# Moving the low halves of a two-part mix from GpSimd to VectorE in a fused attention and routing kernel, with the engines' orders rewritten around them

## The chip, the cores and the metric

The kernel runs on one NeuronCore of one Trainium2 chip. The metric is the time of one execution in microseconds (us). The kernel before takes 3154.09 us, the median of 3 runs (3149.05 to 3154.86).

## What is computed

The input x is 2 sequences of 8192 tokens with 512 features, in fp32. The reference applies two layers, each as x + layernorm(layer(layernorm(x))).

- The first layer mixes each normalised token with the one before it, `m * x + (1 - m) * x_shift`, with four vectors m, and projects the four mixes with 512 x 512 weights to v, k, r and g. A running sum over the tokens, `acc = decay * acc + k * v`, gives `wkv = acc + u * k * v`; then `r * wkv` is normalised within each of 16 heads of 32 features, multiplied by sigmoid(g) and projected with Wo.
- The second layer scores each token against 64 signatures and 8 clusters, sends the scores through a calibration curve of 7 segments, takes the best cluster and in it the best tile, computes a small spline network (a hidden layer of 128 with gelu, two tanh outputs, a table of 16 knots per tile) and adds the chosen tile's direction times the result; a layer norm with gamma and beta follows.

## The kernel before, in words

**Steps.** The 16384 tokens are 32 blocks of 512 (two sequences by 16 blocks, taken alternately). One step of the loop does work of four blocks at once: for block a (the next one) its input statistics, its transposition and the mixes of V and K (`do_mix`); for block s the four projections V, K, R, GATE in that order (`do_proj`); for block h (the one before) the head norm, the output projection, the residual and the scores (`do_norm`); for block e (two before) the routing, the spline network and the final norm (`do_end`). `schedule` writes the first four and the last steps out and loops over the rest.

**Two halves.** Projections run in a reduced form of fp32 in which one operand is kept as a rounded part and a remainder. A mix of 512 tokens by 512 features is made by VectorE (`mix_chunk`, L1221, four chunks into `raw_mix`, two to a buffer), its high half is copied by ScalarE (`high_part`, L605, 128x1024 each, two to a mix), and its low half is the difference (`low_part`: GpSimd at L480, VectorE at L1228, two to a mix). A projection of one 128-feature chunk (`project`, L955 to L957) is 12 matmuls of 128x512: weight high by mix high, weight high by mix low, weight low by mix high, for four chunks. Before the change GpSimd makes the low halves of V, K and GATE and VectorE those of R.

**Orders.** Each engine has a `body` in which the order of its instructions is written out by hand; an engine works strictly in that order, and semaphores tie the engines together. The buffers `raw_mix`, `mix_hi` and `mix_lo` are shared between mixes, so a later mix waits until the low half of the earlier one is made.

The names that the steps touch:
- TensorE: `center_chunk` (L978, takes the heads' means off), `sum_group` (L915, the heads' sums of squares, run between matmuls of a projection), the transposition of the one-hot rows (L1045), the table rows (L1057), `directions_group` (L992), the transposition of the heads' reciprocal roots (L1072) and `spread_chunk` (L985, which spreads them over features), `turn_groups` (L909, input), the output projection (L1106 to L1116), `turn_rows` (L1008, transposes the normalised rows), the scores (L1131) and the hidden layer (L1135).
- VectorE: `tile_scores` (L1359), `curve_link` (15 dependent small instructions), `chosen` (L1372), `gate_centered` (L1261), `head_variance` (L1272), `magnitude` (L1388 and after), `directed` (L1400), `key_times_value` (L1234), `decayed_sum` (L1243, L1246), `head_halves` (L1278), `normalise` (L1268), `low_heads` (L1288), `receive` (L1254), `affine` (L1406, L1410), `delta` (L1206), `residual` (L1296), `scores` (L1352).
- ScalarE: `square_heads` (L649), `values` (L632), `stats_sums` and `stats_squares` (L549, L561), the copies ohT (L736) and tS (L744), `squares_out`, `squares_first` and `squares_end` (L577, L580), each closed by a small instruction (L588), `normalise_first` (L687), `turned_rows` (L694), `gates` (L640), and the exponentials (L703, L835).
- GpSimd: the reciprocal root of the heads' variances as a power (L493), small roots (`root`, L462) and shifts (L467) for the norms, the low halves (L480) and the last addition of the result (`finish`, L486).
- SyncE issues every DMA: weights stream back into three shared slots in each step as earlier projections free them.

The waits that tie them at the places the change touches: `project` waits before its first chunks for the mix's low half (`lo_done`); `project(s, V, m)` for the gates of the step before, `project(s, K, m)` for `values`, `project(s, R, m)` for `key_times_value`, `project(s, GATE, m)` for `receive`. `center_chunk` 2 and 3 wait for `gate_centered` 0 and 1. `spread_chunk` 2 and 3 wait for `normalise` 0 and 1. `turn_rows` waits for `normalise_first`, whose scale comes from a root on GpSimd, whose input is the squares of the rows that `residual` writes.

Of the kernel before, what the change touches and what calls it, by code (L numbers as in the profile page):

```python
# [12 lines left out]
C = D // P  # L13
G = 4
# [89 lines left out]
def build(nc, x, w_proj, w_out, sig_raw, comp_w1, comp_w2, table, directions, vecs, comp_b1,  # L104
          rows, bias_out, bias_comp, consts, spread_rows, w_stream, out):
    ctx = ExitStack()
    with ctx:
# [337 lines left out]
        def _(pool):  # L445
# [43 lines left out]
            def body(s, do_mix, do_proj, do_norm, do_end):  # L489
# [9 lines left out]
                if do_proj:  # L499
                    low_part(s, GATE, 0)  # L500
                    low_part(s, GATE, 1)
# [15 lines left out]
                if do_mix:  # L517
                    low_part(a, V, 0)
# [3 lines left out]
                if do_mix:  # L522
                    low_part(a, V, 1)
                    low_part(a, K, 0)
                    low_part(a, K, 1)

# [8 lines left out]
        def _(act):  # L535
# [160 lines left out]
            def body(s, do_mix, do_proj, do_norm, do_end):  # L696
# [4 lines left out]
                if do_end:  # L701
                    act.wait_ge(routed, GATE_LINKS * e.n + CLUSTER_LINKS)
                    act.activation(ex[1][:], sel[:], ACT.Exp).then_inc(ex_done, 1)  # L703
                if do_proj:
                    values(s, 0)
# [8 lines left out]
                if do_norm:  # L714
                    square_heads(h, 2)
                    square_heads(h, 3)
# [6 lines left out]
                if do_proj:  # L723
                    values(s, 2)
                if do_mix:
# [5 lines left out]
                if do_end:  # L731

                    act.wait_ge(ohT_ps, e.n + 1)
                    if e.least >= 1:
                        act.wait_ge(dirs_ps, G * e.n)
                    act.activation(ohT[:], turn_ps[0][:], ACT.Copy).then_inc(ohT_done, 1)  # L736
                if do_proj:
                    high_part(s, R, 1)
                if do_end:
                    act.wait_ge(tables_ps, e.n + 1)  # L740
                    if e.least >= 1:
# [3 lines left out]
                                   ACT.Copy).then_inc(tS_done, 1)  # L745
                if do_mix:
# [58 lines left out]
                if do_mix:  # L805
                    high_part(a, V, 0)
                if do_norm:
# [3 lines left out]
                if do_mix:  # L811
                    high_part(a, V, 1)
# [8 lines left out]
                if do_norm:  # L821
                    turned_rows(h, 0)
                    normalise_first(h, 1, e if do_end else None)
                if do_proj:
# [73 lines left out]
        def _(pe):  # L898
# [112 lines left out]
            def body(s, do_mix, do_proj, do_norm, do_end):  # L1011
# [7 lines left out]
                if do_proj:  # L1019
                    project(s, V, 0)  # L1020
                if do_end:
# [6 lines left out]
                if do_proj:  # L1028
                    project(s, V, 1)
                if do_norm:  # L1030
                    center_chunk(h, 2)
                    center_chunk(h, 3)
                for p in range(2):
                    if do_proj and do_norm:
                        project(s, V, 2 + p, h, (2 * p, 2 * p + 1))
                    elif do_proj:
                        project(s, V, 2 + p)
# [547 lines left out]
```

## Time and profile before

| what | value |
|---|---|
| runs before: median (lowest to highest) | 3154.09 us (3149.05 to 3154.86) |
| the profiled execution: time, span | 3150.17 us, 3148.4 us |
| mean granted TensorE clock | 0.904 of full speed |
| busy: TensorE, VectorE, ScalarE, GpSimd | 89%, 70%, 58%, 42% of the span |
| HBM traffic | 120 GB/s over the span |

The span runs from the first to the last instruction. An engine is busy while an instruction of its own executes; waiting on a semaphore is not busy. Matmuls are pipelined, so their durations overlap: what one costs is read from start to start. The granted clock is the rate at which TensorE may run, 1.00 being 2.4 GHz and 0.50 being 1.2 GHz.

### The profile page before, as it was taken

What the parts mean: (1) busy time and instruction counts of PE and PEld (TensorE: products, weight loads), DVE (VectorE), ACT (ScalarE), POOL (GpSimd) and SP (SyncE); (2) the same over time, 40 slices, a digit from 0 to 9 for tenths busy, and PEclk for the clock granted to TensorE, in tenths of its full rate; (3) what the DMA queues carried; (4) which work ended last, traced back from release to release, by engine and by line L of the source; (5) the groups of instructions that cost most, each with busy time, mean ns of one, the idle gap of its engine ahead of it and who ended that gap; (6) DMA issues with size and microseconds to landing.
All of it is one profiled execution on the core that took longest, in us unless ns stands there. A gap on an engine that the chain in (4) does not pass through costs nothing.

```text
span 3148.4 us, 40610 instructions
## 1 busy us (share of the span) xinstructions
PE 2803.8 (89%) x12356; PEld 2200.2 (70%) x12356; DVE 2195.6 (70%) x3809; ACT 1831.1 (58%) x3735; POOL 1308.7 (42%) x812
## 2 busy tenths in 40 slices
PE   6799889989889898889898899898898988898984
PEld 5577677767677777677676777676777776776763
DVE  6676777766778666777667777667786667776664
ACT  5465655556565556565556555565655565655444
POOL 2344354443453443444443544434534434444432
PEclk9899889898899898899898898988998988998986
DMA  7333333333343333342333333333433333423310
GB/s 260 127 120 121 121 134 132 110 120 108 121 145 108 119 121 111 129 142 98 121 120 121 133 131 110 120 108 121 145 107 120 121 111 129 144 96 121 107 67 27
DMA packets 93642, 380.11 MB, mean 121 GB/s; under 512 B 7058, under 2 KB 7698, under 8 KB 60948
## 3 DMA queue, kind: packets, MB, share of 16 engines
q1 hardware_dynamic: 93460, 378.41, 35.1%
q14 instruction: 157, 1.29, 0.1%
q8 instruction: 25, 0.41, 0.1%
HBM read 336.44 MB, written 41.94 MB: 120 GB/s over the span
## 4 chain that ended last, share of the span: by engine, by line
PE 27%; DVE 25%; issue 22%; POOL 19%; ACT 6%; DMA 0%; DVEq 0%; POOLq 0%; ACTq 0%; SPq 0%
POOL head_rs L493 11%; DVE raw_mix L1221 8%; POOL mix_lo L480 5%; PE proj_ps L955 4%; PE proj_ps L956 4%; PE proj_ps L957 4%; PE head_ps L1131 4%; DVE acc L1243 4%; PE turn_ps L1135 3%; ACT junk L580 3%; DVE xf L1406 2%; PE head_ps L978 2%; DVE xf L1410 2%; DVE tg L1268 2%; PE turn_ps L915 2%
## 5 line engine op out<-in xcount | busy, mean ns | idle before, releaser
L955 PE MATMUL proj_ps<-mix_hi,w_slot 128*128 128x512 f32 x2048 | 882.8, 431 | 11.0 <-POOL mix_lo L480 10.3
L956 PE MATMUL proj_ps<-mix_lo,w_slot 128*128 128x512 f32 x2048 | 822.7, 402 | 0.0
L957 PE MATMUL proj_ps<-mix_hi,w_slot 128*128 128x512 f32 x2048 | 816.2, 399 | 0.0
L1221 DVE SCALAR_TENSOR_TENSOR raw_mix<-dx,vec,xnT 128x512 f32<-128x512 f32 x512 | 482.2, 983 | 318.0 <-POOL mix_lo L480 313.3
L493 POOL TENSOR_TENSOR head_rs<-head_ve,mhalf 128x64 f32<-128x64 f32 x32 | 351.3, 10979 | 808.0 <-DVE head_ve L1272 808.0
L480 POOL TENSOR_TENSOR mix_lo<-raw_mix,mix_hi 128x1024 fp32r<-128x1024 f32 x192 | 456.5, 2385 | 209.1 <-ACT mix_hi L605 209.1
L955 PEld LDWEIGHTS proj_ps<-mix_hi,w_slot 128*128 128x128 f32 x2048 | 395.7, 193 | 103.8 <-issue 25.8
L957 PEld LDWEIGHTS proj_ps<-mix_hi,w_slot 128*128 128x128 f32 x2048 | 393.1, 192 | 95.6
L956 PEld LDWEIGHTS proj_ps<-mix_lo,w_slot 128*128 128x128 f32 x2048 | 395.5, 193 | 90.3 <-issue 15.1
L605 ACT ACTIVATE mix_hi<-raw_mix 128x1024 fp32r<-128x1024 f32 x256 | 266.1, 1052 | 141.0 <-DVE raw_mix L1221 134.5
L486 POOL TENSOR_TENSOR x<-x,xf 128x512 f32<-128x512 f32 x128 | 223.4, 1765 | 136.0 <-ACT xf L659 136.0
L1131 PEld LDWEIGHTS head_ps<-sigT,xfT 128*128 128x128 f32 x1024 | 215.8, 324 | 0.0
L1131 PE MATMUL head_ps<-sigT,xfT 128*128 128x72 f32 x1024 | 215.6, 409 | 0.0
L1243 DVE TENSOR_TENSOR_SCAN acc<-decay,carry,va 128x512 f32<-128x512 f32 x128 | 192.9, 1507 | 0.0
L632 ACT ACTIVATE va<-proj_ps,vec 128x512 f32<-128x512 f32 x128 | 87.8, 686 | 173.8 <-PE proj_ps L957 170.3
L1135 PE MATMUL turn_ps<-xfT,w1T 128*128 128x512 f32 x256 | 179.9, 867 | 0.0
L1410 DVE SCALAR_TENSOR_TENSOR xf<-xf,row 128x512 f32<-128x512 f32 x128 | 179.7, 1440 | 0.0
L915 PEld LDWEIGHTS turn_ps<-cst,sq 128*128 128x128 f32 x1024 | 153.0, 191 | 22.9 <-ACT sq L649 0.5
L985 PE MATMUL head_ps<-rsT,spreader 128*128 128x512 f32 x128 | 59.7, 510 | 121.2 <-DVE tg L1268 117.5
L580 ACT ACTIVATE junk<-x,kept_mean 128x512 bf16<-128x512 f32 x128 | 92.4, 722 | 126.8 <-DVE x L1296 124.7
L1008 PE MATMUL turn_ps<-cst,xf 128*128 128x128 f32 x256 | 61.4, 418 | 113.0 <-ACT xf L687 112.9
L1352 DVE TENSOR_SCALAR sc<-head_ps,neg_it 128x288 f32<-128x288 f32 x32 | 16.6, 518 | 205.7 <-PE head_ps L1131 205.7
(184 smaller groups left out, 5161.2 us busy)
## 6 DMA issues: line engine op xcount, KB each, us to landing
w_slot<-w_stream SPq DMA_DIRECT2D x250, 1024.0 KB, 5.0
xa<-x SPq DMA_DIRECT2D x32, 1024.0 KB, 5.5
x<-x SPq DMA_DIRECT2D x32, 1024.0 KB, 5.3
out<-x SPq DMA_DIRECT2D x32, 1024.0 KB, 10.5
w_stream<-w_slot SPq DMA_DIRECT2D x2, 2048.0 KB, 9.5
w_plain<-w_proj SPq DMA_DIRECT2D x3, 1024.0 KB, 7.2
w_stream<-o_hi SPq DMA_DIRECT2D x2, 1024.0 KB, 4.5
w_stream<-o_lo SPq DMA_DIRECT2D x2, 1024.0 KB, 4.7
```

The costliest lines, as they stand in the source:

```text
L480: pool.tensor_tensor(mix_lo[q % 2][:, cs, :], raw_mix[p][:], mix_hi[q % 2][:, cs, :].bitcast(F32), ALU.subtract).then_inc(lo_done[q], 1)
L486: pool.tensor_tensor(x1[s.u][:, g, :], x1[s.u][:, g, :], xf[:, g, :], ALU.add).then_inc(fin_done, 1)
L493: pool.tensor_tensor(head_rs[:].rearrange("p g h -> p (g h)"), head_ve[:], mhalf[:], ALU.pow).then_inc(head_rs_done, 1)
L605: act.activation(mix_hi[q % 2][:, cs, :], raw_mix[p][:], ACT.Copy).then_inc(hi_done[q], 1)
L955: pe.matmul(proj_ps[m][:], weight[:, m, 0, cols], hi, start=(c == 0), stop=False)
L956: pe.matmul(proj_ps[m][:], weight[:, m, 0, cols], lo, start=False, stop=False)
L957: last = pe.matmul(proj_ps[m][:], weight[:, m, 1, cols], hi, start=False, stop=(c == C - 1))
L1131: last = pe.matmul(head_ps[1][:, g * COLS:g * COLS + COLS], xfT[:, c, g * P:g * P + P], sigT[:, c, :], start=(c == 0), stop=(c == C - 1))
L1135: last = pe.matmul(turn_ps[0][:], w1T[:, c, :], xfT[:, c, :], start=(c == 0), stop=(c == C - 1))
L1221: dve.scalar_tensor_tensor(raw_mix[c // 2][:, c % 2, :], dx[:, c, :], vec[:, VEC_MV + q, c:c + 1], xnT[:, c, 0:T], ALU.mult, ALU.add).then ...
L1243: dve.tensor_tensor_scan(acc[:, m % 2, :], decay[:, m:m + 1].to_broadcast([P, T]), va[:, m, :], carry[s.u][:, m:m + 1], ALU.mult, ALU.add) ...
L1410: dve.scalar_tensor_tensor(xf[:, g, :], xf[:, g, :], 1.0, row[:, ROW_BETA:ROW_BETA + D], ALU.mult, ALU.add, accum_out=z_sum[:, g:g + 1]).t ...
```

## The change

All low halves of the mixes but those of the very first block's V and K are made by VectorE, in this order in a step: K's at its head, R's, GATE's, and V's for the next block at its end. Around them the orders of ScalarE, TensorE, VectorE and GpSimd are rewritten. The diff, cut:

```diff
@@ GpSimd body @@
-                if do_proj:
-                    low_part(s, GATE, 0)
-                    low_part(s, GATE, 1)
...
-                if do_mix:
-                    low_part(a, V, 0)
...
-                if do_mix:
-                    low_part(a, V, 1)
-                    low_part(a, K, 0)
-                    low_part(a, K, 1)
@@ ScalarE body @@
                     act.activation(ex[1][:], sel[:], ACT.Exp).then_inc(ex_done, 1)
+                if do_norm:
+                    square_heads(h, 2)
+                    square_heads(h, 3)
                 if do_proj:
                     values(s, 0)
...
                 if do_norm:
-                    square_heads(h, 2)
-                    square_heads(h, 3)
...
                     values(s, 2)
-                if do_mix:
-                    stats_mean(a)
-                    stats_squares(a, 0)
-                if do_proj:
-                    values(s, 3)
-                    high_part(s, R, 0)
                 if do_end:
...
                     act.activation(ohT[:], turn_ps[0][:], ACT.Copy).then_inc(ohT_done, 1)
-                if do_proj:
-                    high_part(s, R, 1)
+                if do_mix:
+                    stats_mean(a)
+                    stats_squares(a, 0)
+                if do_proj:
+                    values(s, 3)
+                    high_part(s, R, 0)
                 if do_end:
...
                                    ACT.Copy).then_inc(tS_done, 1)
+                if do_proj:
+                    high_part(s, R, 1)
@@
                     squares_out(h, 2)
-                if do_mix:
-                    high_part(a, V, 0)
-                if do_norm:
                     squares_first(h, 0)
                     squares_out(h, 3)
                     close_squares("b", h, 1)
-                if do_mix:
-                    high_part(a, V, 1)
@@
                     turned_rows(h, 0)
                     normalise_first(h, 1, e if do_end else None)
+                if do_mix:
+                    high_part(a, V, 0)
+                    high_part(a, V, 1)
                 if do_proj:
                     gates(s, 3)
@@ TensorE body @@
                     project(s, V, 0)
+                if do_norm:
+                    center_chunk(h, 2)
+                    center_chunk(h, 3)
                 if do_end:
...
-                if do_proj:
-                    project(s, V, 1)
-                if do_norm:
-                    center_chunk(h, 2)
-                    center_chunk(h, 3)
                 for p in range(2):
                     if do_proj and do_norm:
-                        project(s, V, 2 + p, h, (2 * p, 2 * p + 1))
+                        project(s, V, 1 + p, h, (2 * p, 2 * p + 1))
...
                     last.then_inc(ohT_ps, 1)
                 if do_proj:
-                    project(s, K, 0)
+                    project(s, V, 3)
...
                     last.then_inc(tables_ps, 1)
                 if do_proj:
-                    project(s, K, 1)
+                    project(s, K, 0)
                 if do_end:
                     directions_group(e, 0)
                     directions_group(e, 1)
+                if do_proj:
+                    project(s, K, 1)
@@ VectorE body @@
                     tile_scores(e)
+                if do_norm:
+                    gate_centered(h, 0)
+                    gate_centered(h, 1)
+                if do_proj and s.least >= 1:
+                    low_part(s, K, 0)
+                    low_part(s, K, 1)
                 for k in range(CURVE_LINKS):
-                    if do_norm and k in (0, 4, 7, 11):
-                        gate_centered(h, {0: 0, 4: 1, 7: 2, 11: 3}[k])
+                    if do_norm and k in (5, 9):
+                        gate_centered(h, {5: 2, 9: 3}[k])
...
-                    for c in range(3):
+                    for c in range(C):
                         mix_chunk(s, R, c)
                 if do_norm:
                     head_variance(h)
-                if do_proj:
-                    mix_chunk(s, R, 3)
+                if do_end:
+                    magnitude(e)
+                if do_proj:
                     low_part(s, R, 0)
                     low_part(s, R, 1)
                 if do_end:
-                    magnitude(e)
-                if do_proj:
+                    directed(e, 0)
+                if do_proj:
+                    key_times_value(s, 0)
                     mix_chunk(s, GATE, 0)
                     mix_chunk(s, GATE, 1)
-                if do_end:
-                    directed(e, 0)
-                if do_proj:
-                    key_times_value(s, 0)
                     key_times_value(s, 1)
-                    mix_chunk(s, GATE, 2)
...
                     key_times_value(s, 3)
+                    mix_chunk(s, GATE, 2)
                     mix_chunk(s, GATE, 3)
-                if do_end:
-                    affine(e, 0)
                 if do_norm:
                     normalise(h, 0)
                     normalise(h, 1)
                 if do_proj:
-                    decayed_sum(s, 1)
-                if do_end:
-                    directed(e, 1)
+                    low_part(s, GATE, 0)
+                    low_part(s, GATE, 1)
+                if do_end:
+                    affine(e, 0)
                 if do_norm:
                     normalise(h, 2)
                     normalise(h, 3)
+                if do_end:
+                    directed(e, 1)
+                if do_norm:
                     low_heads(h, 0)
                     low_heads(h, 1)
                 if do_proj:
                     receive(s, 0)
-                    decayed_sum(s, 2)
...
                     affine(e, 1)
                 if do_proj:
-                    decayed_sum(s, 3)
+                    decayed_sum(s, 1)
+                    decayed_sum(s, 2)
+                if s.least == 0:
+                    split_out()
+                if do_norm:
+                    residual(h, 0)
+                if do_proj:
                     receive(s, 1)
                     receive(s, 2)
+                    decayed_sum(s, 3)
                     receive(s, 3)
-                if s.least == 0:
-                    split_out()
+                if do_norm:
+                    residual(h, 1)
                 if do_mix:
                     delta(a)
                     for c in range(C):
                         mix_chunk(a, V, c)
-                if do_norm:
-                    residual(h, 0)
-                if do_mix:
-                    mix_chunk(a, K, 0)
-                    mix_chunk(a, K, 1)
-                if do_norm:
-                    residual(h, 1)
-                if do_mix:
-                    mix_chunk(a, K, 2)
-                    mix_chunk(a, K, 3)
+                    low_part(a, V, 0)
+                    low_part(a, V, 1)
+                    for c in range(C):
+                        mix_chunk(a, K, c)
```

## Rows read from the trace of the kernel before

**Rows 1.** Waits of all engines: us in total, times, longest us

```profile
DVE raw_mix L1221 <- POOL mix_lo L480: 313.3, 62, 7.4
...
PE head_ps L985 <- DVE tg L1268: 117.5, 31, 3.9
...
PE turn_ps L1008 <- ACT xf L687: 112.9, 31, 3.8
```

**Rows 2.** Windows, one step: busy us of each engine, clock, DMA share, GB/s

```profile
2002.75:2098.30 95.55, 87.48 (x387) 68.75 (x387) 67.70 (x119) 56.77 (x116) 40.78 (x25) 0.91 0.36 121
```

**Rows 3.** Windows of 4 us, the same columns

```profile
176.00:180.00 4.00, 1.96 (x12) 1.24 (x11) 0.10 (x1) 3.97 (x10) 3.20 (x3) 1.00 0.28 110
...
2044.00:2048.00 4.00, 2.99 (x7) 2.20 (x8) 3.96 (x8) 3.02 (x8) 0.00 (x0) 0.70 0.28 117
...
2084.00:2088.00 4.00, 3.92 (x19) 3.92 (x20) 1.42 (x2) 3.74 (x7) 1.43 (x2) 0.50 0.63 237
```

**Rows 4.** Chain of work, whole span: start us, us, what

```profile
180.17 3.53 PE head_ps L1131 x32
183.69 3.48 PE turn_ps L1135 x8
206.69 11.00 POOL head_rs L493
...
2181.66 6.74 PE head_ps L1131 x32
2188.39 5.53 PE turn_ps L1135 x8
...
2978.00 11.01 POOL head_rs L493
```

**Rows 5.** Chain of work, one step, the same columns

```profile
2007.28 0.12 PE turn_ps L1023 x2
...
2047.09 0.43 PE proj_ps L955
...
2054.48 0.24 PE proj_ps L955
...
2057.29 0.45 PE turn_ps L909 x4
...
2071.59 0.83 ACT junk L580 x2
...
2081.86 0.70 POOL rs_c L462
```

**Rows 6.** Timeline of GpSimd: start us, us, engine, line, operation

```profile
2022.27 10.99 POOL L493 TENSOR_TENSOR head_rs<-head_ve,mhalf 128x64 f32<-128x64 f32 x1 [25.50 <-DVE head_ve L1272]
...
2036.60 2.41 POOL L480 TENSOR_TENSOR mix_lo<-raw_mix,mix_hi 128x1024 fp32r<-128x1024 f32 x1 [0.94 <-ACT mix_hi L605]
2040.72 2.37 POOL L480 TENSOR_TENSOR mix_lo<-raw_mix,mix_hi 128x1024 fp32r<-128x1024 f32 x1 [1.72 <-ACT mix_hi L605]
```

**Rows 7.** Timeline of VectorE, the same columns

```profile
2004.42 0.68 DVE L1261 SCALAR_TENSOR_TENSOR tg<-tg,head_ps 128x512 f32<-128x512 f32 x1
...
2016.39 2.07 DVE L1221 SCALAR_TENSOR_TENSOR raw_mix<-dx,vec,xnT 128x512 f32<-128x512 f32 x3
...
2024.72 1.23 DVE L1228 TENSOR_TENSOR mix_lo<-raw_mix,mix_hi 128x1024 fp32r<-128x1024 f32 x1 [0.21 <-ACT mix_hi L605]
...
2037.03 2.52 DVE L1221 SCALAR_TENSOR_TENSOR raw_mix<-dx,vec,xnT 128x512 f32<-128x512 f32 x1
...
2040.80 2.84 DVE L1410 SCALAR_TENSOR_TENSOR xf<-xf,row 128x512 f32<-128x512 f32 x1
2043.56 0.68 DVE L1410 SCALAR_TENSOR_TENSOR xf<-xf,row 128x512 f32<-128x512 f32 x1
```

**Rows 8.** Groups by line: busy us, mean ns, idle before

```profile
L605 ACT ACTIVATE mix_hi<-raw_mix 128x1024 fp32r<-128x1024 f32 x256 | 266.1, 1052 | 141.0 <-DVE raw_mix L1221 134.5 <-PE proj_ps L957 4.8 <-ACT junk L577 1.7
...
L687 ACT ACTIVATE xf<-x,nb_c,rs_c 128x512 f32<-128x512 f32 x128 | 96.7, 807 | 0.3 <-POOL nb_c L467 0.2
```

More of the change, by code:

```diff
@@ L724, in body @@
                     values(s, 2)
+                if do_end:
+                    act.wait_ge(ohT_ps, e.n + 1)
+                    if e.least >= 1:
+                        act.wait_ge(dirs_ps, G * e.n)
+                    act.activation(ohT[:], turn_ps[0][:], ACT.Copy).then_inc(ohT_done, 1)
                 if do_mix:
@@ L731, in body @@
                 if do_end:
[L733 to L736, printed above, removed]
-                if do_proj:
-                    high_part(s, R, 1)
-                if do_end:
                     act.wait_ge(tables_ps, e.n + 1)
@@ L1027, in body @@
                     last.then_inc(comp_ps, 1)
-                if do_proj:
-                    project(s, V, 1)
-                if do_norm:
-                    center_chunk(h, 2)
-                    center_chunk(h, 3)
                 for p in range(2):
                     if do_proj and do_norm:
-                        project(s, V, 2 + p, h, (2 * p, 2 * p + 1))
+                        project(s, V, 1 + p, h, (2 * p, 2 * p + 1))
                     elif do_proj:
-                        project(s, V, 2 + p)
+                        project(s, V, 1 + p)
                     elif do_norm:
@@ L1428, in body @@
                     head_variance(h)
-                if do_proj:
-                    mix_chunk(s, R, 3)
-                    low_part(s, R, 0)
-                    low_part(s, R, 1)
                 if do_end:
@@ L1435, in body @@
                 if do_proj:
-                    mix_chunk(s, GATE, 0)
-                    mix_chunk(s, GATE, 1)
+                    low_part(s, R, 0)
+                    low_part(s, R, 1)
                 if do_end:
@@ L1441, in body @@
                     key_times_value(s, 0)
+                    mix_chunk(s, GATE, 0)
+                    mix_chunk(s, GATE, 1)
                     key_times_value(s, 1)
-                    mix_chunk(s, GATE, 2)
                 if do_norm:
@@ L1458, in body @@
                 if do_proj:
-                    decayed_sum(s, 1)
+                    low_part(s, GATE, 0)
[3 more added lines that the diff above has]
+                if do_norm:
+                    normalise(h, 2)
+                    normalise(h, 3)
                 if do_end:
@@ L1462, in body @@
                 if do_norm:
-                    normalise(h, 2)
-                    normalise(h, 3)
                     low_heads(h, 0)
```

## The prediction

> **What bounds the kernel now.** I read the waits of TensorE first. It loses time at two places, once each in nearly every step: at the third spread_chunk (L985), which waits for VectorE's normalise, 117.5 us over 31 waits, and at turn_rows (L1008), which waits for ScalarE's normalise_first, 112.9 us over 31 [rows 1]. That is 3.8 and 3.6 us a step. Next came the windows: one step takes 95.55 us, of which TensorE is busy 87.48, VectorE 67.70, ScalarE 56.77 and GpSimd 40.78, at a mean granted clock of 0.91 [rows 2]. So no engine is full, and TensorE is nearest to it. The short windows tell the rest: behind the first wait the clock is 0.70 over 4 us, behind the second 0.50, that is the lower level, 1.2 GHz [rows 3]. What this costs can be read off: the scores (L1131) take 6.74 us and the hidden layer (L1135) 5.53, where the same work early in the run, at the full clock, took 3.53 and 3.48 [rows 4]; and a matmul behind the first wait takes 0.43, where a projection at the full clock does its twelve in 2.81 (2054.48 to 2057.29), 0.234 each [rows 5].
>
> The timelines show why normalise is late. While GpSimd subtracts the low halves of GATE (2.41 and 2.37 us, [rows 6]), VectorE's mix takes 2.52 us where three together take 2.07 otherwise, and its affine 2.84 where the next takes 0.68 [rows 7]. Each ends when GpSimd's ends or just after. That is 1.8 + 2.2 = 4.0 us in front of normalise, as long as the wait. The second wait ends a chain: residual(h, 1) stands on VectorE behind two mixes of K, which wait for GpSimd's low half of V (313.3 us in 62 waits, [rows 1]).
>
> **The change, term by term.** Sums are per step, against the step of 95.55 us.
>
> *Six low halves leave GpSimd and come to VectorE.* GpSimd loses six of about 2.4 us [rows 6], 14.3 in all, off the path as such. VectorE gains six of 1.23, the time of R's low half there now [rows 7], 7.4 in all, and loses the 4.0 of stretching: 67.7 + 3.4 = 71 us in a step of 80 or more. VectorE stays under TensorE, so only order decides.
>
> *First wait.* After K's last projection TensorE has the transposes, R 0 (2.81) and two spread matmuls, over 3.5 us; VectorE has one key_times_value and two mixes, about 0.69 each (2.07 for three, [rows 7]), and then normalise 0 and 1, which now stand ahead of low halves and affine. They finish within R 1's next 2.81 us. The wait goes: -3.9. Its slow clock goes with it: five matmuls at 0.43 for 0.23 are 1.0, and the four spread and direction matmuls between, some 0.7 by the same ratio: -1.7.
>
> *Second wait.* I count from the end of the output projection (W). squares_out(3) and its close end 1.15 later, the root on GpSimd 0.70 more [rows 5], now with nothing but small work ahead of it. Residual 1 follows receive 3, by my count at W + 2.1, and takes two of 0.69, to 3.5; two squares at 0.85 (0.83 to the second's start, [rows 5]) and a close reach 5.5, root and shift 6.5. ScalarE is by then held by gates 2 and turned_rows 0, whose input TensorE gives at W + 6.7, and comes to normalise_first 1 at W + 7.9; two of 0.807 [rows 8] end at 9.4. TensorE arrives at W + 9.5 (three projections of 2.81 and one group of transposes, 1.1). The wait goes, with 0.1 us to spare at the end but 1.4 at residual: -4.0 with the small one at the first rows. The clock stays up: scores -3.2, hidden -2.05, transposes about -0.6: -5.85.
>
> *High halves of V behind turned_rows 0* put two ScalarE instructions of 1.05 [rows 8] and gates 3 ahead of turned_rows 1, for which the scores' third group waits: +0.45, between 0 (rows turned early) and 2.1 (both halves in the way).
>
> *Chunks 2 and 3 centred one projection sooner.* Today gate_centered 0 starts at 2004.42 and so ends 2.25 us before the end of V 0, at 2007.28 [rows 5, 7], which is where center_chunk 2 now needs it. Of this cover the faster hidden layer takes 2.05, and 1.4 more goes because K's mixes, behind V's low halves, end some 1.0 after the scores, and a high half of 1.05 then precedes the first exponential: a new wait of 1.2, between 0 and 3.
>
> *Magnitude ahead of R's low halves.* VectorE stands some 4 us for tS, idle that is not needed elsewhere; behind it lie 23 instructions of 0.67 to 0.69, four of 1.23 and some 4 us of small ones, 24.5 to receive 0, for which GATE 0 waits. TensorE, from the matmuls that tS is copied from, has eight projections of 2.81 and some 3 of small groups, 25.5, and the copy comes 1.5 after those (a high half stands ahead of it): 1.5 + 24.5 - 25.5 is a wait of 0.5, between 0 and 2.
>
> *At nothing:* values 0 behind the squares of chunks 2 and 3 (four more us of ScalarE's queue, K 0 needs them over 10 us later); one-hot transposes ahead of V 3 (VectorE is through chosen 2 us before); K's low halves at the head of the step (done some 12 us before K 0); residual 0 ahead of receive 1 to 3 (its root follows the output's second group by 2.1, residual and receive 2.1 more, GATE 1 comes 6.1 after that group). Without these covers, each microsecond costs 29. SP's order is as it was: R's weights are released by V 1 and V 3, the latter 1.3 us later and needed over 10 us after it. No transfer is added.
>
> *A rule that speaks against it.* R's low half ran at 1.23 us on VectorE from 2024.72, inside GpSimd's power of 10.99 us from 2022.27 [rows 6, 7]: that power holds nothing up, while subtractions on GpSimd do. The Trainium skill (SBUF — State Buffer, Who interferes with whom) says that a VectorE instruction with two SBUF inputs and a GpSimd instruction that reads SBUF exclude each other for the whole instruction. By that rule the power too would hold every subtraction on VectorE, and the time would be rival B's; the row says otherwise.
>
> **Sum:** 95.55 - 3.9 - 1.7 - 4.0 - 5.85 + 0.45 + 1.2 + 0.5 = 82.25, so 13.3 a step. From the power at 206.69 to that at 2978.00 [rows 4] lie 29 full steps of 95.56; 29 x 13.3 = 386. The first steps and the drained last ones I leave as they are. The profiled execution is 3150.17, its span 3148.4; the median of the runs shown is 3154.09, 3.9 more. 3150.2 - 386 + 3.9 = **2768 us**.
>
> **Rivals.** *A, the second wait stays.* The chain to the last normalise_first has 0.1 us at its end; a stretch of VectorE by the final adds on GpSimd, which stay, could make it over 3 late, and then wait and slow clock stay as they are. Then 4.0 and 5.85 are not won, and 0.45 not lost: 13.3 - 9.4 = 3.9 a step, 113 in all, 3041. Against it: 1.4 us of slack at the residual, and the early window that idles 2.04 us and keeps a clock of 1.00 [rows 3], with scores at 3.53 behind it [rows 4]: lateness short of that size costs itself alone. Chance 0.13.
> *B, the power holds VectorE.* Magnitude and all behind it would start at the power's end, 6.6 us later by my count, and GATE 0 with them: 29 x 6.6 = 191, so 2959. The row at 2024.72 speaks against it. 0.04.
> *C, slower: the clock.* In place of two long waits stand three or four short ones, at GATE 0, in the scores and at center_chunk 2. If the clock fell in the scores and stayed at its lower level through hidden, V 0, V 1 and V 2, some 24 us of work would take twice as long: 82.3 + 24 = 106, or 3154 + 29 x 10.7 = 3464. It decides from 13.3 us of work at half the rate on. For it: the lower level holds through 12 us of scores and hidden now. Against it: the 2.04 us that left the clock up [rows 3]. 0.04.
> *D, no change.* The waits move: VectorE, 3.4 fuller, runs late everywhere, and what the two waits give, new ones at GATE 0 and center_chunk 2 take, about 13 a step: 3154. For it speaks that VectorE now carries all low halves in the row that feeds K, R and GATE; against it that it keeps some 10 us idle. 0.03.
> The forecast itself has 0.76.
>
> **Numbers.** Without any of the new waits the gain is 15.45 a step, 448 in all, 2706; some 20 more may come from the first and last steps, 2685. With the new waits at their upper ends (2.1 + 3 + 2 for 2.15) it is 5 less a step, 2913. With B the range reaches 2960, and A, C and D, 2 in 10, are left out. The forecast's own likely part is 2700 to 2840. A measurement of this kernel tells about 0.2%, 6 us, from no change. Faster: the forecast, A and B, 0.93; same: D, 0.03; slower: C, 0.04.
>
> **What would show it.** Right: no wait over 2 us at L985 and L1008; scores near 3.5 and hidden near 3.5 us; a mean clock near 1.00; powers 82 us apart; low halves at about 1.2 on VectorE; mix and affine unstretched between K 3 and normalise; a new wait near 1 us at L978. Wrong, if L1008 still waits over 3 us with a clock of 0.5 behind it (A), if VectorE's low halves last up to 11 us beside the power (B), or if the clock is low where no long wait precedes it (C).

## The result, and the profile after

The changed kernel takes 2820.18 us (median of 4 runs, 2815.24 to 2822.74); the kernel before, beside it, 3151.57 (4 runs, 3148.74 to 3154.86). The ratio is 0.8946, 95% interval 0.8929 to 0.8964: faster by 331 us, where 386 were forecast. The time lies in the forecast's range and in its own likely part, 52 us above the point.

The profiled execution takes 2815.24 us, its span 2813.4. Line numbers from TensorE's code on are 11 lower than before (ScalarE's are 10 lower): `center_chunk` is L967, `spread_chunk` L974, `turn_rows` L997, the scores L1120, the hidden layer L1124, `mix_chunk` L1210, VectorE's low half L1217, `gate_centered` L1250, `tile_scores` L1348.

From the waits (us in total, times, longest us) of the kernel after:

```profile
PE head_ps L967 <- DVE tg L1250: 74.1, 31, 4.3
...
DVE prod L1348 <- issue: 35.3, 12, 3.1
...
PE proj_ps L944 <- DVE va L1243: 9.4, 2, 8.4
...
PE turn_ps L997 <- ACT xf L677: 3.2, 1, 3.2
...
DVE raw_mix L1210 <- POOL mix_lo L480: 2.3, 1, 2.3
...
PE head_ps L974 <- DVE tg L1257: 0.4, 1, 0.4
```

Both waits of [rows 1] are gone: `spread_chunk` has waited once, for 0.4 us, and `turn_rows` once in the drained steps. The 313.3 us that VectorE's mixes stood for GpSimd's low halves are 2.3. GATE 0 waits only at the run's start. A wait is there that was not: the third `center_chunk`, 31 times, 74.1 us. The row with "issue" is explained below.

From the page of the kernel after, busy time and groups of instructions (busy us, mean ns, idle before); the last row is the same group of mixes in the kernel before:

```profile
PE 2632.1 (94%) x12356; PEld 2086.2 (74%) x12356; DVE 2219.2 (79%) x3997; ACT 1828.7 (65%) x3735; POOL 851.8 (30%) x624
...
L1210 DVE SCALAR_TENSOR_TENSOR raw_mix<-dx,vec,xnT 128x512 f32<-128x512 f32 x512 | 354.8, 751 | 5.9 <-POOL mix_lo L480 2.3
L1217 DVE TENSOR_TENSOR mix_lo<-raw_mix,mix_hi 128x1024 fp32r<-128x1024 f32 x252 | 297.2, 1221 | 47.4 <-ACT mix_hi L595 46.4
...
L1221 DVE SCALAR_TENSOR_TENSOR raw_mix<-dx,vec,xnT 128x512 f32<-128x512 f32 x512 | 482.2, 983 | 318.0 <-POOL mix_lo L480 313.3
```

A low half takes 1.22 us on VectorE, and a mix is down from 0.98 to 0.75, so nothing stretches the mixes any more. TensorE is busy for 94% of the span.

Then the steps, cut from one power of the heads to the next as in [rows 2] (us; busy us of TensorE, its loads, VectorE, ScalarE, GpSimd; clock, DMA share, GB/s), three steps of the kernel after:

```profile
878.92:959.55 80.63, 79.25 (x389) 63.08 (x388) 68.68 (x124) 56.51 (x117) 26.27 (x19) 1.00 0.42 143
1802.30:1896.06 93.76, 89.57 (x389) 71.06 (x388) 68.66 (x124) 56.51 (x117) 26.53 (x20) 0.87 0.36 124
1896.06:1976.67 80.61, 79.24 (x389) 63.08 (x388) 68.66 (x124) 56.46 (x117) 26.29 (x19) 1.00 0.41 143
```

Before, each of the 29 full steps took 95.56 us. Now they are of two kinds. Seventeen take 80.79 on the mean; all but two of them are within 0.2 of 80.6 and at a clock of 1.00, and those two (82.16 and 82.17, at 0.98) each follow a step of over 93. I call the seventeen short. Twelve, every second one except at the two ends of the run, take 85.05 to 94.31, mean 89.31; I call them long. Together that is 29 steps of 84.31. VectorE's work is the same in both kinds (68.66). The long ones have more TensorE time, since their clock is lower (0.87 in the row shown).

From the timeline of TensorE in the kernel after, one long step (scores at 1857.46) and the next short one:

```profile
1857.46 3.73 PE L1120 MATMUL head_ps<-sigT,xfT 128*128 128x72 f32 x32
1861.03 3.65 PE L1124 MATMUL turn_ps<-xfT,w1T 128*128 128x512 f32 x8
...
1873.23 3.75 PE L967 MATMUL head_ps<-va,cst 128*128 128x512 f32 x4 [4.06 <-DVE tg L1250]
...
1879.34 0.63 PE L945 MATMUL proj_ps<-mix_lo,w_slot 128*128 128x512 f32 x1
...
1894.70 0.63 PE L946 MATMUL proj_ps<-mix_hi,w_slot 128*128 128x512 f32 x1
...
1896.27 0.39 PE L945 MATMUL proj_ps<-mix_lo,w_slot 128*128 128x512 f32 x1
...
1964.18 1.96 PE L967 MATMUL head_ps<-va,cst 128*128 128x512 f32 x4 [1.24 <-DVE tg L1250]
```

Scores and hidden layer run in 3.57 and about 3.5 us from start to start, as at the full clock in [rows 4], and nothing waits between them. The difference comes behind V 0: the third `center_chunk` stands for 4.06 us in the long step and for 1.24 in the short one. Behind the 4.06 a matmul takes 0.63 where it takes 0.39 at the full clock, all through V 1 and V 2 to 1895. In windows of 4 us the granted clock is 0.50, the lower level of 1.2 GHz, from 1872 to 1892, some 20 us, and 1.00 again from 1896 (two of these windows, the columns as above):

```profile
1884.00:1888.00 4.00, 4.00 (x15) 3.48 (x14) 1.31 (x2) 0.96 (x3) 0.00 (x0) 0.50 0.13 23
...
1896.00:1900.00 4.00, 4.00 (x22) 3.34 (x21) 0.00 (x0) 3.44 (x9) 3.94 (x1) 1.00 0.06 8
```

Behind the 1.24 nothing is slower.

What VectorE does meanwhile shows in its timeline in the kernel after:

```profile
1868.19 0.19 DVE L1333 TENSOR_TENSOR hot<-cst,first 128x32 f32<-128x32 f32 x1
1871.25 0.79 DVE L1348 TENSOR_TENSOR prod<-sc,hot 128x64 f32<-128x64 f32 x4 [2.87 <-issue]
1872.07 0.42 DVE L1352 TENSOR_REDUCE sel<-prod 128x32 f32<-128x256 f32 x1
1872.40 1.27 DVE L1250 SCALAR_TENSOR_TENSOR tg<-tg,head_ps 128x512 f32<-128x512 f32 x2
...
1961.92 0.19 DVE L1333 TENSOR_TENSOR hot<-cst,first 128x32 f32<-128x32 f32 x1
1962.15 0.84 DVE L1348 TENSOR_TENSOR prod<-sc,hot 128x64 f32<-128x64 f32 x4
```

Between the last instruction of one step's body (`hot`) and the first of the next (`tile_scores`) VectorE stands for 2.87 us, with no semaphore of another engine to wait for; one step later there is no gap. The loop over the steps writes two steps out per turn. It has 13 turns and so jumps back 12 times, and the waits list 12 such stands, 35.3 us in all. Right behind `tile_scores`, the first work after the jump, stands `gate_centered`, for which the third `center_chunk` waits.

The stand is not new. The waits of the kernel before hold it, in a row that my prediction did not read. VectorE's timeline in [rows 7] is from a step without the jump; the second row here is from the step after it:

```profile
DVE prod L1359 <- issue: 35.7, 12, 3.1
...
2101.62 0.84 DVE L1359 TENSOR_TENSOR prod<-sc,hot 128x64 f32<-128x64 f32 x4 [3.05 <-issue]
```

There `gate_centered` 0 had to be done only behind V 1, one projection of 2.81 later; no TensorE wait came of it.

### The profile page after: what moved, and what is told of

Same layout as the page of the kernel before. It is cut to its first block, busy times and chain, and to the rows that moved or that the text cites. A ratio compares the mean times of both kernels' runs of the same rounds, so it can differ in the third digit from the quotient of the medians.

```text
span 2813.4 us, 40644 instructions
## 1 busy us (share of the span) xinstructions
PE 2632.1 (94%) x12356; PEld 2086.2 (74%) x12356; DVE 2219.2 (79%) x3997; ACT 1828.7 (65%) x3735; POOL 851.8 (30%) x624
## 4 chain that ended last, share of the span: by engine, by line
PE 64%; DVE 21%; issue 8%; ACT 5%; POOL 1%; DVEq 0%; DMA 0%; ACTq 0%; SPq 0%; POOLq 0%
PE proj_ps L944 14%; PE proj_ps L946 12%; PE proj_ps L945 12%; PE turn_ps L904 4%; DVE raw_mix L1210 3%; PE head_ps L967 3%; DVE mix_lo L1217 3%; PE turn_ps L1104 2%; PE turn_ps L1105 2%; DVE tg L1257 2%; PE head_ps L1103 2%; PE head_ps L1104 2%; PE head_ps L1105 2%; PE turn_ps L1103 2%; DVE xf L1395 2%
## 5 line engine op out<-in xcount | busy, mean ns | idle before, releaser
L1210 DVE SCALAR_TENSOR_TENSOR raw_mix<-dx,vec,xnT 128x512 f32<-128x512 f32 x512 | 354.8, 751 | 5.9 <-POOL mix_lo L480 2.3
L1217 DVE TENSOR_TENSOR mix_lo<-raw_mix,mix_hi 128x1024 fp32r<-128x1024 f32 x252 | 297.2, 1221 | 47.4 <-ACT mix_hi L595 46.4
L967 PE MATMUL head_ps<-va,cst 128*128 128x512 f32 x256 | 140.3, 675 | 85.5 <-DVE tg L1250 74.1
L486 POOL TENSOR_TENSOR x<-x,xf 128x512 f32<-128x512 f32 x128 | 196.2, 1553 | 64.9 <-ACT xf L649 64.5
L462 POOL TENSOR_TENSOR rs_e<-ve_e,mhalf 128x2 f32<-128x2 f32 x64 | 60.0, 938 | 462.7 <-ACT ve_e L578 462.7
L967 PEld LDWEIGHTS head_ps<-va,cst 128*128 128x128 f32 x256 | 49.9, 206 | 148.9 <-issue 148.8
L639 ACT ACTIVATE sq<-head_ps 128x512 f32<-128x512 f32 x128 | 75.3, 598 | 115.8 <-PE head_ps L967 100.7
L904 PE MATMUL turn_ps<-cst,sq 128*128 128x16 f32 x1024 | 146.5, 259 | 0.0
L567 ACT ACTIVATE junk<-xf 128x512 bf16<-128x512 f32 x128 | 80.6, 629 | 67.5 <-DVE xf L1389 63.4
L1399 DVE SCALAR_TENSOR_TENSOR xf<-xf,row 128x512 f32<-128x512 f32 x128 | 123.3, 1002 | 0.0
```

The lines of the kernel that those rows point to most:

```text
L486: pool.tensor_tensor(x1[s.u][:, g, :], x1[s.u][:, g, :], xf[:, g, :], ALU.add).then_inc(fin_done, 1)
L904: return pe.matmul(turn_ps[1][:, col:col + H], sq[:, m, g * P:g * P + P], cst[:, CST_HEADVAR + m * H:CST_HEADVAR + m * H + H], start=(m == ...
L967: pe.matmul(head_ps[m % 2][:], center, va[:, m, :], start=True, stop=True).then_inc(centered, 1)
L1210: dve.scalar_tensor_tensor(raw_mix[c // 2][:, c % 2, :], dx[:, c, :], vec[:, VEC_MV + q, c:c + 1], xnT[:, c, 0:T], ALU.mult, ALU.add).then ...
L1217: dve.tensor_tensor(mix_lo[q % 2][:, cs, :], raw_mix[p][:], mix_hi[q % 2][:, cs, :].bitcast(F32), ALU.subtract).then_inc(lo_done[q], 1)
L1399: dve.scalar_tensor_tensor(xf[:, g, :], xf[:, g, :], 1.0, row[:, ROW_BETA:ROW_BETA + D], ALU.mult, ALU.add, accum_out=z_sum[:, g:g + 1]).t ...
```

## The experiments

All runs have the kernel before beside them on the same chip, 3148.76 us in the first four and 3149.68 in the others (medians of 7). Steps are cut between the same powers. Line numbers shift with each edit: `center_chunk` is L989 in the turned loop; the tile names in the rows (`tg`, `xf`, `va`, `onehot`) stay the same.

### The loop's end put where VectorE waits anyway

The theory: VectorE's stand at the jump makes the long steps. The rival: the clock falls by itself behind the short wait. The edit keeps VectorE's order of instructions and only moves the point at which its loop jumps back, to behind `head_variance`, ahead of the wait for tS:

```diff
-            def body(s, do_mix, do_proj, do_norm, do_end):
+            def head(s, do_mix, do_proj, do_norm, do_end):
...
                 if do_norm:
                     head_variance(h)
+
+            def tail(s, do_mix, do_proj, do_norm, do_end):
...
+            head(Step(2, 0, 4), *full)
+            with eng.Fori(2, BLOCKS - 1) as j:
+                tail(Step(j, 0, 4), *full)
+                head(Step(j, 1, 5), *full)
+                tail(Step(j, 1, 5), *full)
+                head(Step(j + 1, 0, 6), *full)
```

> The changed kernel with VectorE's loop cut at another place: the loop's end falls between head_variance and magnitude, where VectorE waits some 5 us for tS anyway; the order of its instructions is the same. Loop theory: every second step VectorE stands 2.9 us between curve_link's last instruction and tile_scores, at the loop's end, and that is what makes the wait at center_chunk 2 (L967) 4.2 us instead of 1.2 in those steps and lets the clock fall behind it. Then all steps take about 80.6 us, powers are 80.6 apart, the wait is 1.1 to 1.3 in each, the clock near 1.00, and the time is 2820 - 29 x (84.3 - 80.6) = 2713 us. Clock theory: the clock falls of itself every other step, from the several short waits, and the long wait is only its company. Then steps still alternate between 80.6 and 85 to 94, and the time stays at 2800 to 2830.

Measured: 2707.62 us (2705.47 to 2710.46), 0.8598 of before (0.8584 to 0.8613), 113 us less than the changed kernel. From its waits:

```profile
DVE hp L1399 <- ACT tS L755: 158.6, 32, 5.1
...
PE head_ps L989 <- DVE tg L1272: 39.7, 31, 2.5
```

Two of its steps by windows, the columns as above:

```profile
1409.31:1489.87 80.56, 79.18 (x389) 63.08 (x388) 68.63 (x124) 56.42 (x117) 25.82 (x19) 1.00 0.41 144
1489.87:1570.38 80.51, 79.13 (x389) 63.02 (x388) 68.69 (x124) 56.47 (x117) 25.51 (x20) 1.00 0.42 144
```

All 29 steps take 80.47 to 80.66 us at a clock of 1.00, and no stand of VectorE's with "issue" is left in the waits. The jump now falls into the wait for tS, which is 5.1 at the longest, where the kernel after has 5.08 with no jump there: the stand costs nothing. The third `center_chunk` waits 1.28 a time. The theory holds and the rival falls: no long step was the clock's own doing.

### The two centrings put later, loop as it was

```diff
                     project(s, V, 0)
-                if do_norm:
-                    center_chunk(h, 2)
-                    center_chunk(h, 3)
...
                         project(s, V, 1 + p)
...
+                    if do_norm and p == 0:
+                        center_chunk(h, 2)
+                        center_chunk(h, 3)
```

> The changed kernel with chunks 2 and 3 centred one projection later again (behind V 1 and its sums, ahead of V 2); all else as in the change. Loop theory: center_chunk 2 comes 5.5 us later on TensorE, which covers gate_centered even in the steps with VectorE's 2.9 us stand at the loop's end. The wait at L967 goes in all steps, the clock stays near 1.00, V 2 waits some 0.2 for the squares of chunk 3, steps take 79.4 to 79.8 us, and the time is 2820 - 29 x 4.7 = 2684 us (2670 to 2700), less than with the turned loop. Clock theory: the short waits that are left (0.2 in V 2) are fewer, the clock falls less often: 2700 to 2790. If centring early was of use elsewhere (variance sooner), the time is not below 2820.

Measured: 2713.47 us (2712.29 to 2714.89), 0.8615 (0.8601 to 0.863). The wait at `center_chunk` is gone and so are the long steps (80.07 to 81.65), although VectorE still stands 12 times. But 29 us of the expected gain are missing. The time lies in the range that I gave the clock theory, but the steps do not bear that theory out: their clock is 0.98 to 1.00. From its waits, and from VectorE's timeline in one of its steps:

```profile
PE turn_ps L1032 <- DVE onehot L1361: 36.2, 32, 6.4
DVE prod L1348 <- issue: 34.6, 12, 3.0
...
1081.81 0.69 DVE L1250 SCALAR_TENSOR_TENSOR tg<-tg,head_ps 128x512 f32<-128x512 f32 x1 [1.93 <-ACT sq L639]
```

The transposition of the one-hot rows waits now. With chunks 2 and 3 centred later, ScalarE's squares come later, and with them `gate_centered` 2 and 3, which stand between VectorE's curve links (VectorE waits 1.93 us for the squares in the step shown); the one-hot rows stand behind those.

### Both together, and a place between

`center_chunk` 2 and 3 in the same late place, but with the loop of the first experiment:

> The turned loop with chunks 2 and 3 centred behind V 1, as in the run with the later centring. Theory: that run's steps alternated between 80.08 and 81 to 81.7 us because VectorE's 2.9 us stand at the loop's end made the one-hot rows late (L1032 waited 1 us a step on average); with the turned loop all steps take 80.1, and the time is 2707.6 - 29 x 0.45 = 2694 us (2688 to 2702). If something else made the one-hot rows late, steps still alternate, and the time is 2705 to 2715.

Measured: 2697.22 us (2695.64 to 2697.48), 0.8565 (0.8551 to 0.858): the time is as expected, the reason only in part. The wait for the one-hot rows is still 29.6 us in 32, where it was 36.2, so most of it belongs to the late place and not to the jump; with the jump moved the kernel takes 16 us less. Then the place between, only the ten small matmuls of the spline output later:

```diff
                     project(s, V, 0)
-                if do_norm:
-                    center_chunk(h, 2)
-                    center_chunk(h, 3)
...
                     last.then_inc(comp_ps, 1)
+                if do_norm:
+                    center_chunk(h, 2)
+                    center_chunk(h, 3)
                 for p in range(2):
```

> The turned loop with chunks 2 and 3 centred one small group later, behind the two-column matmuls (L1015, L1017) instead of ahead of them. Theory: what is left of the new wait is 1.2 us in every step because gate_centered 0 ends that much after V 0; the small group takes 0.9 to 1.0 and fills it. The wait falls to 0.2 to 0.3, steps from 80.54 to 79.6, and the time to 2707.6 - 29 x 0.9 = 2681 us (2675 to 2695). Rival: VectorE or ScalarE sets the step by then, the wait moves on to the squares in V 1 and V 2 or to the one-hot rows, and the time is 2700 to 2710.

Measured: 2674.67 us (2672.1 to 2674.95), 0.8494 (0.848 to 0.8508): the fastest version, 145 us below the changed kernel and just under the expected range. The wait at `center_chunk` in its list:

```profile
PE head_ps L989 <- DVE tg L1272: 7.5, 27, 1.5
```

Two of its steps by windows:

```profile
1391.02:1470.67 79.65, 79.30 (x388) 63.40 (x387) 68.64 (x124) 56.47 (x117) 25.82 (x20) 1.00 0.42 146
1470.67:1549.94 79.27, 78.89 (x386) 63.03 (x385) 68.64 (x124) 56.35 (x117) 25.51 (x19) 1.00 0.42 146
```

The wait of 1.28 is 0.28 a time, and the one-hot rows are in time. TensorE is busy for all but 0.4 us of a step at the full clock, so little is left to win by removing waits.

### One part alone in the kernel before: GATE's low halves

Is the first wait of [rows 1] made by GpSimd stretching VectorE? GATE's low halves go to VectorE, behind `normalise` 1, and nothing else changes:

```diff
-                if do_proj:
-                    low_part(s, GATE, 0)
-                    low_part(s, GATE, 1)
@@ VectorE body @@
                     normalise(h, 1)
                 if do_proj:
+                    low_part(s, GATE, 0)
+                    low_part(s, GATE, 1)
```

> The kernel before with one part of the change: GATE's two low halves on VectorE, behind normalise 1. Theory: GpSimd's two subtractions were what stretched VectorE's mix (2.52) and affine (2.84) ahead of normalise. Then mix and affine take about 0.7, the first wait (L985, 3.8 us a step) goes with the slow clock behind it, 5.6 a step, and the second stays: 3152 - 29 x 5.5 = 2992 us (2980 to 3020). Rival: it was the order (affine and decayed_sum ahead of normalise) that made the wait: it stays at 2 us or more, and the time is 3090 to 3150.

Measured: 3001.06 us (2982.94 to 3026.2), 0.9528 (0.9464 to 0.9592). From its waits:

```profile
PE turn_ps L1005 <- ACT xf L684: 77.0, 31, 3.8
PE head_ps L1005 <- ACT xf L684: 73.6, 30, 2.5
...
PE proj_ps L952 <- DVE va L1251: 38.6, 30, 2.1
```

And `affine` in the groups by line (busy us, mean ns, idle before):

```profile
L1407 DVE SCALAR_TENSOR_TENSOR xf<-xf,row 128x512 f32<-128x512 f32 x128 | 83.8, 690 | 0.0
```

`spread_chunk` no longer waits, and `affine` takes 0.69 on the mean, where it took 1.44. A step takes 90.51 on the mean, 5.05 less than before; the prediction's two terms for this wait make 5.6. The second wait stays, as expected; that it grows at the first rows (`head_ps`, 73.6 us against 11.2 before) and that a smaller one comes at GATE 0 was not expected. The four runs lie further apart than elsewhere: in the profiled one the steps take 87.75 to 94.12 us, at clocks of 0.98 to 0.91.

### The other part alone: the residuals ahead of the mixes

```diff
@@ GpSimd body @@
-                if do_mix:
-                    low_part(a, V, 0)
...
                 if do_mix:
+                    low_part(a, V, 0)
                     low_part(a, V, 1)
@@ ScalarE body @@
                     normalise_first(h, 1, e if do_end else None)
+                if do_mix:
+                    high_part(a, V, 0)
+                    high_part(a, V, 1)
@@ VectorE body @@
+                if do_norm:
+                    residual(h, 0)
...
                     receive(s, 3)
...
+                if do_norm:
+                    residual(h, 1)
                 if do_mix:
                     delta(a)
```

(The two later calls of `residual`, behind V's mixes and among K's, are taken out.)

> The kernel before with another part of the change alone: residuals ahead of receive and of the mixes on VectorE, and with them V's high halves behind normalise_first 1 on ScalarE and V's low halves behind the last shift on GpSimd, which stays their engine. Theory: the second wait (L1008, 3.6 us) came from the mixes and low halves ahead of the residual. It goes and the clock stays up through scores (3.5 us) and hidden (3.5): 9.9 a step, of which up to 3 come back as later mixes of K with GpSimd's low halves: 3152 - 29 x 9 = 2891 us (2850 to 2940). Rival: normalise_first is late for another reason (the squares on ScalarE), the wait stays above 2 us, and the time is 3100 or more.

Measured: 3001.91 us (3000.12 to 3004.38), 0.9531 (0.9515 to 0.9547): 111 us short of what I expected. From its waits:

```profile
DVE raw_mix L1219 <- POOL mix_lo L480: 119.7, 32, 4.3
PE head_ps L983 <- DVE tg L1266: 117.4, 31, 3.9
PE head_ps L976 <- DVE tg L1259: 110.3, 49, 5.7
```

From the timeline of VectorE in one of its steps:

```profile
1081.87 4.81 DVE L1219 SCALAR_TENSOR_TENSOR raw_mix<-dx,vec,xnT 128x512 f32<-128x512 f32 x4 [3.77 <-POOL mix_lo L480]
...
1089.36 1.94 DVE L1312 TENSOR_SCALAR pos<-den 128x32 f32<-128x32 f32 x1
...
1098.88 0.79 DVE L1357 TENSOR_TENSOR prod<-sc,hot 128x64 f32<-128x64 f32 x4 [3.49 <-issue]
```

The wait at `turn_rows` is gone. But the mixes of K, behind V's low halves on GpSimd, start 3.77 us late, run 4.81 instead of the 2.74 that four take in the kernel after, and the routing behind them is stretched by K's low halves; `gate_centered` is late and `center_chunk` stands for 110.3 us, about what is missing, longest where the jump adds its stand (the last row). So this order pays little while V's and K's low halves stay on GpSimd. (That moving those two alone makes up the rest was not tried.)

### One part taken back

Two runs undo one part each in the kernel with the turned loop (2707.62). First GATE's low halves back to GpSimd, where they were before:

```diff
@@ GpSimd body @@
+                if do_proj:
+                    low_part(s, GATE, 0)
+                    low_part(s, GATE, 1)
@@ VectorE body @@
                     normalise(h, 1)
-                if do_proj:
-                    low_part(s, GATE, 0)
-                    low_part(s, GATE, 1)
```

> The turned loop with GATE's two low halves back on GpSimd, at their place of before; all other low halves on VectorE. Theory: GpSimd's subtractions stretch VectorE's mix and affine again, by up to 1.7 each, while VectorE saves 2.45 of its own; normalise 0 and 1 stand ahead of affine now, so only the mix's stretch comes ahead of spread_chunk 2, within the 1.5 us of cover, and the rest shows as a later receive 0: GATE 0 waits 0.5 to 1.5 a step. 2707.6 + 29 x 0.5 to 1.5 = 2722 to 2751 us. Rival: the order alone closed the first wait, and moving GATE's halves was of no use once normalise stands ahead: 2700 to 2712.

Measured: 2751.38 us (2750.79 to 2754.59), 0.874 (0.8726 to 0.8755), 1.54 more a step, at the upper end of the expected range. No wait comes back at `spread_chunk`: with `normalise` ahead of `affine` the first wait stays closed even with GATE's halves on GpSimd. So far the rival is right; that moving the halves was of no use is not. GATE 0 waits for `receive` instead (9.4 us of this row lie at the run's start):

```profile
PE proj_ps L969 <- DVE va L1268: 42.6, 31, 8.4
```

The mixes are stretched again, 0.875 us for 0.749, by the groups:

```profile
L1235 DVE SCALAR_TENSOR_TENSOR raw_mix<-dx,vec,xnT 128x512 f32<-128x512 f32 x512 | 419.0, 875 | 5.9 <-POOL mix_lo L502 2.3
```

Then both residuals back behind `delta` and V's mixes:

```diff
                 if do_mix:
                     delta(a)
                     for c in range(C):
                         mix_chunk(a, V, c)
+                if do_norm:
+                    residual(h, 0)
+                    residual(h, 1)
+                if do_mix:
                     low_part(a, V, 0)
```

(The two earlier calls of `residual` are taken out.)

> The turned loop with both residuals put back behind delta and the mixes of V (5 us of work, stretched by GpSimd's final adds to about 7), all low halves on VectorE. Theory: the chain to normalise_first had 1.4 us to spare; it is now some 7 late for rows 0 and 1 already. Waits of 3 to 5 us come back at both turn_rows (L1008 of before), the clock falls through scores and hidden, and a step takes 9 to 15 us more: 2970 to 3140. Rival: the second wait came from GpSimd's low halves alone and not from where the residual stands: it stays below 2 us and the time is 2710 to 2770.

Measured: 2927.1 us (2923.24 to 2930.14), 0.9296 (0.9278 to 0.9313), 7.4 more a step. From its waits:

```profile
PE head_ps L1019 <- ACT xf L699: 132.4, 30, 4.5
```

The second wait comes back at 4.4 us a step, now at the first rows alone. The clock is 0.96 to 0.98 over a step and not lower, and the time lies 43 us under the expected range. So the wait's return was expected rightly, and the fall of the clock behind it was expected too large.

## Why the prediction was right, and where its size was off

**What bounds it, and the two waits.** Right, with one addition. For the second wait the runs show both directions: with the new order alone it is gone, though that paid little by itself, and with the residuals back it returns and costs 7.4 us a step. The first wait is gone when GATE's low halves alone move (5.05 us a step). But it does not return when they go back in the new order: `normalise` ahead of `affine` is enough to close it too, and the halves then cost 1.54 a step, at GATE 0. The change did two things for the first wait, and in these runs either was enough; the prediction credits them together.

**The sum.** Against the short step it holds closely. Of the 8.07 us in which TensorE was idle in a step [rows 2] 1.37 are left: 6.7 less, as -3.9, -4.0 and +1.2 make. TensorE's busy time fell by 8.24, from 87.48 to 79.24, where the two clock terms (1.7 and 5.85) make 7.55: they were 0.7 too small. The +0.45 in the scores and the +0.5 at GATE 0 did not come: neither row is in the waits after, beyond the start. So the short step is 80.6 and not 82.25.

**The step that failed** is "a new wait of 1.2, between 0 and 3", at `center_chunk` 2. Its working had the cover of 2.25 us right (and the short steps wait 1.24 for it), but it was read from a step without the jump and left out that VectorE stands about 2.9 us (35.3 / 12) at each jump of the loop, just ahead of `gate_centered`. With it the wait is 4.06 in the step shown, above the upper bound. Behind it the clock is at its lower level, and the term had no price for that; a falling clock stood only in rival C. A long step is 8.5 us longer than a short one (89.31 to 80.79): 2.9 of it the stand, 5.6 on the mean the clock. Twelve long steps at 7.06 over the forecast 82.25 are 85 us, seventeen short ones at 1.46 under it give back 25, and the first and last steps give back 9 more: 51 over the sum for the profiled execution, 2764.2 against 2815.24. That the time came within 2% of the point is in part luck, since two errors the other way took 34 of the 85 us off.

**The rivals.** A fell: the second wait is gone. B fell: the two low halves of R run inside the power at their usual time.

```profile
1802.30 10.55 POOL L493 TENSOR_TENSOR head_rs<-head_ve,mhalf 128x64 f32<-128x64 f32 x1 [29.00 <-DVE head_ve L1261]
...
1808.87 2.36 DVE L1217 TENSOR_TENSOR mix_lo<-raw_mix,mix_hi 128x1024 fp32r<-128x1024 f32 x2
```

These two are from the timelines of GpSimd and VectorE of the kernel after: the power lasts until 1812.85, and two low halves take 2.36 beside it. The rule that the Trainium skill states (SBUF — State Buffer, Who interferes with whom) is not borne out for this power; the stretched rows looked at here lie beside GpSimd's subtractions and additions (in the kernel after an `affine` of 0.69 takes 1.77 at 1834.62, beside an addition that GpSimd starts at 1833.81). C did not decide, but its mechanism is what the long steps lose: the lower level held from the wait through V 1 and V 2. It came behind a wait of 4 us, not behind the short ones. D fell: of 7.4 us of waits a step, 1.24 came back in a short step and 4.06 in the long one shown, and none at GATE 0.

## What to carry to other kernels

The row with releaser "issue" that came once per jump was the loop's own end: look for such rows on each engine, and count them as waits that are hidden only by the slack of what stands behind them. Read both kinds of step where a loop writes out two. Moving an order so that a consumer needs its input sooner spends such cover; here the cheapest repair was not the order but the place of the jump, put where the engine waits for something else in any case (113 us for no instruction more). And parts that lean on one another, here the residuals and the low halves, have to be tried together: alone, the residuals' move lost 111 of the 258 us expected of it.

## What the runs showed of the hardware that was not expected

- The loop's end costs VectorE 2.9 us a jump (35.3 us in 12; 35.7 in 12 before), in a loop whose turn has twice the 124 VectorE instructions of a step. ScalarE stands at its own jump too: in the kernel after up to 2.2 us ahead of `square_heads` (15.0 us in 7) and up to 1.1 ahead of the exponential behind it (11.1 in 12). The turned loop leaves ScalarE's jump where it was, and no long step is left. The Trainium skill (Runtime: NRT & Kernel Launch, Instruction fetch mechanics) says that a jump to instructions outside those held makes the engine fetch them first. The trace agrees: from 1868 to 1872, around the stand shown, the DMA record of the kernel after has only these three packets of instructions (packets, MB, share of 16 engines), and at the same place one step later, 1960 to 1964, none.

```profile
q14 instruction: 3, 0.02, 2.0%
```

  Such a packet starts about 0.9 us into each of the 12 stands. For which engine it is, the record does not say.
- After a stand of TensorE of 1.24 us the clock was still 1.00; behind stands of 3.99 to 4.30 us the twelve long steps lost between 4 and 14 us against a short one, in the same order of instructions. What sets the size within that was not tried. With the residuals taken back, a stand of 4.4 us cost a clock of 0.96 to 0.98 over the step and no more.
- GpSimd's subtraction stretches small VectorE instructions with one input too: a 128x32 `tensor_scalar` took 1.94 us beside K's low halves (the row at 1089.36), where the same one takes 0.18 on the mean in the kernel after. The reciprocal just ahead of it, beside the same subtractions, took its usual 0.35, so it is not all instructions with one input.
